# Keys from raw transposed tokens, and eight token staging buffers in the first groups, in a fused attention and expert layer

### What is the reference?

```python
def attn(x, Wq, Wk, Wv, Wfc, bfc, gamma, beta):   # x: layernormed tokens, (4, 8192, 1024)
    q, k, v = x @ Wq, x @ Wk, x @ Wv
    scores = q @ k.T / 32, causal
    out = softmax(scores) @ v
    out = layer_norm(out + v, gamma, beta)
    return out @ Wfc + bfc

def ffn(x, ...):                                  # x: layernormed
    base = x @ base_W.T + base_b
    shared = (x @ shared_A.T) @ shared_B.T
    gate = softmax(x @ router_W.T + router_b)     # top 2 of 6, rank-16 experts
    return base + shared + routed

x = x + _layernorm(attn(_layernorm(x), ...))
x = x + _layernorm(ffn(_layernorm(x), ...))
```

### Which lines change?

Superblocks 0 to 3 keep their normalized, transposed keys. From superblock 4 on the stage "pt" is gone. The host hands over the tokens a second time, transposed (`xkt`, f32), and GpSimd issues one DMA per superblock from DRAM to DRAM ("kc") that converts them to bf16 in `kscr`. They are raw, neither centred nor scaled: Wk is centred row by row when it is loaded, so that the mean of a key drops out of the scores, 1/32 is folded into `wa`, and 1/sigma of a key is the per-partition scale of the exp. The queries of these groups still need normalized transposed tokens: their 1/sigma and mean/sigma go through a small DRAM tensor (`rscr`), come back broadcast over the partitions ("rl"), and GpSimd multiplies and subtracts them on the f32 transposed tokens ("xq", twice a group). Odd groups visit superblocks in the order g-1, g, g-2, ... instead of g, g-1, ....

Up to the last weight row, loads use 8 staging buffers (3 of `xs`, 2 of `xb`, and `av`, `hT`, `sq`, which are idle then) and are issued by SyncE; later loads use the 3 of `xs` and stay with GpSimd. The load order follows `ORDER`. Stores of superblocks 0 to 3 move to groups 2 and 3 ("ds").

```diff
@@ schedule
 def kbs_of(g):
     kbs = list(range(g + 1))
-    return kbs[::-1] if g % 2 == 1 else kbs
+    if g % 2 == 0:
+        return kbs
+    kbs = kbs[::-1]
+    return [kbs[1], kbs[0]] + kbs[2:]
@@ prep_of
     if g == 2:
-        return sb(3) + w_entries(nth("wf"))
+        return ([[("ds", 0, 0)]] + xe(sbt(3), own(4)) + [[("ds", 0, 1)]]
+                + w_entries(nth("wf")) + kc(4))
     if g == 3:
-        return sb(4) + w_entries(nth("bw") + [NTH["lb", 0]])
+        return ([[("ds", 0, 2)]] + xe(other(4), own(5)) + [[("ds", 0, 3)]]
+                + w_entries(nth("bw") + [("lb", 0)]) + kc(5))
     if g == 4:
-        return sb(5, 6)
+        return kc(6) + xe(other(5), own(6), other(6))
     if g + 2 < NG:
-        return sb(g + 2)
+        return kc(g + 2) + xe(own(g + 2), other(g + 2))
@@ steps of a group
+            if NDIR <= g + 1 < NG:
+                if n == len(steps) // 4:
+                    out.append(("rl", g + 1, 0))
+                for u in range(2):
+                    if n == (u + 2) * len(steps) // 4:
+                        out.append(("xq", g + 1, u))
@@ staging slots
+        s = n % XSE if n < NEARLY else (n - NEARLY) % XS     # XSE = 8, XS = 3
@@ SyncE
+                for n in range(XSE):
+                    load(e, n)
...
+                    elif stage == "rl":
+                        e.wait_ge(rs_out[g % 2], 16 * (k // 2 + 1))
...
+                        e.dma_start(out=tmp[:], in_=rscr[g:g + 1].rearrange(
+                                "a k p -> a (k p)").broadcast_to([128, 512])
+                                ).then_inc(rb_in, 16)
@@ GpSimd
+                    elif stage == "kc":
+                        e.dma_start(out=kscr[ms],
+                                    in_=dr["xkt"][ms]).then_inc(kc_done[ms], 16)
+                    elif stage == "xq":
...
+                        e.wait_ge(xq_in, 16 * (n + 1))
+                        e.wait_ge(rb_in, 16 * (g + 1 - NDIR))
...
+                        e.tensor_mul(out=x3, in0=x3,
+                                     in1=row(u)).then_inc(xqm_rdy, 1)
+                        e.wait_ge(xqm_rdy, n + 1)
+                        e.tensor_sub(out=xh[:, o:o + D].rearrange(
+                                "p (c q) -> p c q", c=NCH),
+                            in0=x3, in1=row(2 + u)).then_inc(xq_rdy, 1)
@@ ScalarE, step S
                         e.activation(out=pt_ap(m, lo),
                                      in_=bank_of(b)[:, lo:256],
-                                     func=AF.Exp, scale=SCALE,
+                                     func=AF.Exp,
+                                     scale=(1.0 if kt < 4 * NDIR
+                                            else rk[:, kt:kt + 1]),
                                      bias=cst[:, 1:2]).then_inc(free[b], 1)
@@ VectorE, load of Wk
-                            e.tensor_copy(out=wfc[:, c * D:(c + 1) * D],
-                                          in_=xs_ap(ms)).then_inc(
-                                              xs_free[ms % XS], 1)
+                        e.bn_stats(out=st_n[:, 0:6], in_=x[:, 0:512])
+                        e.bn_stats(out=st_n[:, 6:12], in_=x[:, 512:1024])
+                        e.drain()
+                        e.bn_aggr(out=st_n[:, 12:14], in_=st_n[:, 0:12])
+                        e.drain()
+                        e.tensor_scalar(
+                            out=wfc[:, ms * D:(ms + 1) * D], in0=x,
+                            scalar1=st_n[:, 12:13], scalar2=None,
+                            op0=ALU.subtract).then_inc(xs_free[SLOT[n]], 1)
@@ TensorE, queries
                             else:
-                                e.wait_ge(xh_in[g % YR], 16 * (g // YR + 1))
+                                e.wait_ge(xq_rdy, 2 * (g + 1 - NDIR))
```

More of the change, by code:

```diff
@@ L28 @@
 XS = 3
+XSE = 8
+AV_SLOT, HT_SLOT, SQ_SLOT = 5, 6, 7
 XB = 2
@@ L34 @@
 NH = 113
[L38 to L49, removed]
+SRCS = {"wq": "wqt", "wk": "wkt", "wv": "wv", "wf": "wfc", "bw": "basewt", "x": "xkv"}
 EPI = [[], ["h0"], ["h1"], ["h2"], ["h3"], ["ss"], ["a0"], ["a1"], ["v0"], [],
        ["x0", "a2"], ["n0", "a3"], ["r0", "v1"], ["m0"], ["x1", "t0"],
-       ["n1"], ["r1"], ["m1"], ["t1"], ["s"], ["gt"], [], ["w"], ["f0"],
+       ["n1"], ["r1"], ["m1"], ["t1"], ["s"], ["gt"], [], [], ["w"], ["f0"],
        ["f1", "u0"], [], ["o0", "f2"], ["f3", "u1"], [], ["o1"]]
@@ L82, in x_entries @@
         for lag, st in ((3, "pt"), (2, "pb"), (1, "pr"), (0, "pa")):
-            if 0 <= k - lag < n:
+            if 0 <= k - lag < n and (st != "pt"
+                                     or tiles[k - lag] < 4 * NDIR):
                 e.append((st, 0, tiles[k - lag]))
@@ L94, in w_entries, with own, other @@
         if k >= 1:
-            e.append(("wd", 0, items[k - 1]))
+            e.append(("wd",) + items[k - 1])
         if k < n:
-            e.append(("ws", 0, items[k]))
+            e.append(("ws",) + items[k])
         out.append(e)
     return out
+def own(s):
+    return [4 * s, 4 * s + 2]
+def other(s):
+    return [4 * s + 1, 4 * s + 3]
 def prep_of(g):
-    nth = lambda k: [NTH[k, c] for c in range(NCH)]
-    sb = lambda *k: x_entries([4 * i + j for i in k for j in range(4)])
+    nth = lambda k: [(k, c) for c in range(NCH)]
+    xe = lambda *t: x_entries(sum(t, []))
+    kc = lambda s: [[("kc", 0, s)]]
+    sbt = lambda s: [4 * s + j for j in range(4)]
     if g == 0:
-        return sb(1)
+        return xe(sbt(1))
     if g == 1:
-        return sb(2) + w_entries(nth("wv"))
+        return xe(sbt(2)) + w_entries(nth("wv"))
     if g == 2:
-        return sb(3) + w_entries(nth("wf"))
+        return ([[("ds", 0, 0)]] + xe(sbt(3), own(4)) + [[("ds", 0, 1)]]
+                + w_entries(nth("wf")) + kc(4))
     if g == 3:
-        return sb(4) + w_entries(nth("bw") + [NTH["lb", 0]])
+        return ([[("ds", 0, 2)]] + xe(other(4), own(5)) + [[("ds", 0, 3)]]
+                + w_entries(nth("bw") + [("lb", 0)]) + kc(5))
     if g == 4:
-        return sb(5, 6)
+        return kc(6) + xe(other(5), own(6), other(6))
     if g + 2 < NG:
-        return sb(g + 2)
+        return kc(g + 2) + xe(own(g + 2), other(g + 2))
     return []
@@ L122, in schedule @@
     out = []
-    for c in range(2 * NCH):
-        out.append(("pc", 0, c))
+    for c in range(NCH):
+        out += [("pc", "wq", c), ("pc", "wk", c)]
     out.append(("A0", 0, 0))
@@ L128, in schedule @@
         out.append(("A1", 0, k))
[L129 to L130 removed]
+        if k:
+            out.extend(xe[k - 1])
     out.append(("xh", 0, 0))
@@ L179, in schedule @@
                 out.extend(prep.pop(0))
-            if g and n == len(steps) // 2:
-                if g + 1 < NG:
-                    out.append(("xh", g + 1, 0))
+            if g and g + 1 < NDIR and n == len(steps) // 2:
+                out.append(("xh", g + 1, 0))
+            if NDIR <= g + 1 < NG:
[4 more added lines that the diff above has]
+                        out.append(("xq", g + 1, u))
         while held:
@@ L217, with item_of, stage_slots @@
 ORDER = schedule()
+XSEQ = [t for st, _, t in ORDER if st == "pa"]
+XPOS = {t: n for n, t in enumerate(XSEQ)}
+def item_of(tag):
+    if tag[0] in ("pa", "pb"):
+        return ("x", tag[2])
+    return (tag[1], tag[2])
+ITEMS = [item_of(tag) for tag in ORDER if tag[0] in ("pa", "pc", "ws")]
+NTH = {it: n for n, it in enumerate(ITEMS)}
+NEARLY = NTH["lb", 0] + 1
+def stage_slots():
+    slots, nth, after_, seen = [], [], {}, {}
+    for n in range(len(ITEMS)):
+        s = n % XSE if n < NEARLY else (n - NEARLY) % XS
+        if s in seen:
+            after_.setdefault(seen[s][-1], []).append(n)
+        nth.append(len(seen.setdefault(s, [])))
+        seen[s].append(n)
+        slots.append(s)
+    return slots, nth, after_, {s: len(v) for s, v in seen.items()}
+SLOT, SLOT_NTH, LOADS_AFTER, SLOT_USES = stage_slots()
 MBASE = [sum(4 * (k + 1) for k in range(g)) for g in range(NG)]
@@ L314, in kv_places @@
              if st == "AV"}
-    pt_at = {ms: n for n, (st, g, ms) in enumerate(ORDER) if st == "pt"}
+    pb_at = {ms: n for n, (st, g, ms) in enumerate(ORDER) if st == "pb"}
+    ds_at = {s: n for n, (st, g, s) in enumerate(ORDER) if st == "ds"}
+    kc_at = {s: n for n, (st, g, s) in enumerate(ORDER) if st == "kc"}
     at, last = {}, 0
     for kb, s, used in KV_LOADS:
-        last = max(last, av_at[used], pt_at[4 * kb + 3])
+        last = max(last, av_at[used], pb_at[4 * kb + 3], kc_at.get(kb, 0),
+                   ds_at.get(s, 0))
         at.setdefault(last, []).append((kb, s, used))
@@ L421, in build @@
         bfc_in = sem("bfc_in")
-        xs_in = [sem(f"xs_in{b}") for b in range(XS)]
-        xs_free = [sem(f"xs_free{b}") for b in range(XS)]
+        xs_in = [sem(f"xs_in{b}") for b in range(XSE)]
+        xl_in = [sem(f"xl_in{b}") for b in range(XS)]
+        xs_free = [sem(f"xs_free{b}") for b in range(XSE)]
         wq_rdy = sem("wq_rdy")
         wk_rdy = sem("wk_rdy")
+        lb_in = sem("lb_in")
```

(152 more changed lines are left out.)

164 lines of the change are left out of this document (102 added, 62 removed).

### Where does the old version spend its time?

The page is one execution under the profiler, slowest core; times in us unless marked ns, Lnnn a source line. Parts: engine busy times, 40 slices in busy tenths (PEclk is TensorE's granted clock), DMA queues, the critical chain, the costliest instruction groups (busy, mean ns, idle before and its releaser), DMA issues.

```text
span 1732.6 us, 39703 instructions; the slowest of 8 cores (1708.8 to 1732.6 us)
## 1 busy us (share of the span) xinstructions
PE 1536.7 (89%) x13316; PEld 1230.8 (71%) x13316; DVE 786.2 (45%) x1627; ACT 724.4 (42%) x1654; POOL 125.7 (7%) x226
## 2 busy tenths in 40 slices
PE   4765559798989999999999999999999999999984
PEld 1454447576867878778787787888788788778862
DVE  1543635553635454462626444435443533343343
ACT  2446465433434435343444443444344333333432
POOL 3111111000000000000010000010000000000000
PEclk9987889899999999999999999999999999999997
DMA  7565675845464558484683792695585177447610
GB/s 205 168 201 152 183 182 168 222 147 147 150 216 157 197 168 265 141 264 151 198 245 142 233 318 70 214 298 160 197 275 212 74 260 246 153 159 254 236 58 25
DMA packets 71778, 325.31 MB, mean 188 GB/s; under 512 B 9135, under 2 KB 9263, under 8 KB 49056
## 3 DMA queue, kind: packets, MB, share of 16 engines
q1 hardware_dynamic: 39168, 209.73, 37.0%
q0 software_dynamic: 32416, 113.03, 21.1%
HBM read 262.78 MB, written 58.20 MB: 185 GB/s over the span
## 4 chain that ended last, share of the span: by engine, by line
PE 73%; DMA 8%; DVE 6%; ACT 5%; issue 4%; DVEq 3%; ACTq 1%; POOL 0%; SPq 0%; POOLq 0%
PE psS L1306 22%; PE psO L1331 22%; PE psE L1468 6%; PE psE L1351 6%; PE psE L1408 6%; PE psE L1282 5%; DMA s_xs<-xkv 2%; DMA vscr<-s_xk 1%; PE psE L1255 1%; DMA s_xs<-wkt 1%; DMA s_xs<-wfc 1%; DVEq L1017 1%; DMA s_xs<-wqt 1%; PE psE L1479 1%; PE psE L1437 1%
## 5 line engine op out<-in xcount | busy, mean ns | idle before, releaser
L1306 PE MATMUL psS<-s_qp,s_ktile 128*128 128x256 bf16 (+1 forms) x4352 | 554.9, 272 | 37.2 <-ACT s_ptb L774 21.9
L1331 PE MATMUL psO<-s_ptb,s_vtile 128*128 128x256 bf16 (+1 forms) x4352 | 560.2, 273 | 24.8 <-DVE s_ptb L1007 18.4
L1306 PEld LDWEIGHTS psS<-s_qp,s_ktile 128*128 128x128 bf16 x4352 | 413.7, 99 | 117.6 <-issue 43.9
L1331 PEld LDWEIGHTS psO<-s_ptb,s_vtile 128*128 128x128 bf16 x4352 | 420.4, 99 | 80.9 <-issue 27.9
L774 ACT ACTIVATE s_ptb<-psS,s_cst 128x256 bf16<-128x256 f32 (+1 forms) x544 | 253.4, 468 | 345.5 <-PE psS L1306 325.2
L1027 DVE TENSOR_TENSOR s_acc<-s_acc,s_ptb 128x256 f32<-128x256 f32 (+1 forms) x528 | 220.3, 417 | 303.6 <-ACT s_ptb L774 258.2
L1071 DVE SCALAR_TENSOR_TENSOR s_av<-psE,s_sc_a,s_cbc 128x512 f32<-128x512 f32 x60 | 45.1, 752 | 161.7 <-PE psE L1408 161.3
L1468 PE MATMUL psE<-s_bw,s_xnT 128*128 128x512 bf16 x488 | 117.1, 383 | 1.5 <-ACT s_xnT L855 1.5
L1408 PE MATMUL psE<-s_wfc,s_hT 128*128 128x512 bf16 x480 | 113.4, 379 | 2.1 <-DVE s_cbc L959 2.1
L1351 PE MATMUL psE<-s_yb,s_wv 128*128 128x256 bf16 x960 | 114.6, 273 | 0.0
L1351 PEld LDWEIGHTS psE<-s_yb,s_wv 128*128 128x128 bf16 x960 | 93.8, 98 | 10.9
(11 more groups left out here) (183 smaller groups left out, 1250.4 us busy)
## 6 DMA issues: line engine op xcount, KB each, us to landing
s_ktile<-kscr SPq DMA_DIRECT2D x84, 1024.0 KB, 6.8
s_vtile<-vscr SPq DMA_DIRECT2D x84, 1024.0 KB, 10.0
s_xs<-xkv POOLq DMA_DIRECT2D x64, 512.0 KB, 6.6
s_xb<-xq POOLq DMA_DIRECT2D x32, 512.0 KB, 7.8
out<-s_xb POOLq DMA_DIRECT2D x32, 512.0 KB, 4.0
vscr<-s_xk SPq DMA_DIRECT2D x48, 256.0 KB, 8.7
kscr<-s_ks SPq DMA_DIRECT2D x48, 256.0 KB, 7.1
yscr<-s_xh POOLq DMA_DIRECT2D x15, 512.0 KB, 3.5
```

The source lines that it names most:

```text
L1306: mm = e.matmul(out=bank_of(b)[:, lo:256], lhsT=ktile[:, ko:ko + 128], rhs=qp[:, qo + lo:qo + GQ], start=c == 0, stop=c == NCH - 1)
L1331: mm = e.matmul(out=psO[:, c * GQ + lo:(c + 1) * GQ], lhsT=vtile[:, vo:vo + 128], rhs=pt_ap(m, lo), start=ms == 0 and c % 2 == 0, stop=las ...
```

### How fast was the old version?

| | before |
|---|---|
| time, median of 3 | 1731.94 us |
| the profiled execution's own time | 1734.17 us |
| its span, core 0 | 1732.6 us |
| PE busy / DVE / ACT / POOL | 1536.7 / 786.2 / 724.4 / 125.7 us |
| mean granted TensorE clock, core 0 | 0.965 of full |
| DMA moved | 325.31 MB, mean 188 GB/s |
| chain that ended last: PE / DMA / DVE / ACT / issue | 73% / 8% / 6% / 5% / 4% |

### What did the forecast say?

The prediction took TensorE as the bound from about 400 us, and staging buffers feeding DVE and ACT as limiting before 300 us. It summed 1732 - 30 (transposes) - 10 (stalls) - 37 (early loads) = 1655 us, range 1622 to 1695.

### Faster or slower?

The edit cost 0.96% of the run time.

The changed kernel takes 1750.64 us (median of 4, 1746.23 to 1754.57) against 1733.14 us of before in the same comparison: a ratio of 1.0096, 95% interval 1.0063 to 1.0129. It is slower by about 17 us, where 1655 us was forecast. In some executions, whatever the kernel, the cores of one die or of both show a lower granted clock and take some per cent longer; such executions are left out of the ratios and of the medians here.

What follows compares the result with a forecast made beforehand.

Steps and rivals of the forecast that it cites:

- TensorE binds from about 400 us on: From about 400 us TensorE limits the kernel: busy 391 of 400 us between 800 and 1200 us.
- the vanished transposes of 48 tiles: Removing these transposes saves TensorE about 30 us; after 300 us, 344 of the 384 take 27.0 us.
- 10 us of stalls: Of 16.6 us of TensorE idle before the transposes after 300 us, 10 us counted as won.
- eight buffers win about 37 us in the first groups: In the first groups eight staging buffers let loads run ahead, instead of three feeding DVE and ACT: about 37 us won.
- the net term: Early gain of 37 us: about 11 Wq/Wk, half of 32.4 normalization wait, some 10 Wv, Wfc and base_W.
- the faster loads: Wq and Wk, 8.4 MB, load in 32 us at 266 GB/s instead of 44 us at 205: about 11 us won.
- the converting copies, the f32 query loads and GpSimd's arithmetic: Added work sharing DMA engines at 0.65 and using GpSimd; issued a group ahead, so put at no cost.
- the strongest way to a slower time: In-order GpSimd holds back token loads, some 8 us in each of 12 groups: about 1745 us; slower given 0.04.

### Why was the prediction wrong?

The time of the changed kernel was forecast at 1655 us, with 0.94 for faster, and came out at 1750.6 us, slower than before by 1.0096. The main cause is one transfer that the sum did not contain. Twelve times a core stores four numbers for each of 128 tokens transposed, as 512 dense writes of 4 bytes, and for some 10 us after them other packets slow down, on this core and on the others: 445 to 534 packets of at most 8 KB a core took over 2 us, where before 12 to 40 did and 309 ns is usual for 8 KB. With that store replaced by four rows of constants, all else and all waits in place, the kernel took 1691.3 us, a ratio of 0.9773 to before. With an extra 512 writes of 4 bytes beside those four rows, into a tensor that nobody reads, it took 1690.4 us, 0.978, when they lay 64 bytes apart, and 1767.9 us, 1.0204, when they lay dense. The dense writes cost about 56 us of the changed kernel (1.0096 - 0.9773, of 1733 us); the interval of the 0.9773 is 0.9691 to 0.9855, so this can be 15 us off either way.

Point by point; a group is 256 queries, and group g attends over superblocks 0 to g of 512 tokens:

- That TensorE binds from about 400 us on, and that the vanished transposes of 48 tiles are worth 30 us busy and 10 us of stalls: the mechanism held. With the small writes out, groups 5 to 15, in which 36 of the 48 tiles had been transposed, took 1288 us in place of 1320, 32 us less, and TensorE was busy for 1240 of the 1267 us from 350 to 1617 us. With the writes spread they took 1297 us, so the gain is known to some 10 us only. With the dense writes in they took 1308 us: 20 us were given back there.
- That eight buffers win about 37 us in the first groups: the size of the net term was off. One step of its sum does not come out either: it gave the 8.4 MB of Wq and Wk 44 us at 205 GB/s, but that is 41 us, which leaves 9 us for the faster loads in place of 11. Measured, group 0 ended 9 us earlier (85 in place of 94). The lead at the end of group 2 was 13 us, and without the small writes it was 14 us at the end of group 4. The buffers alone did bring what was hoped: with three in place of eight, and the small writes as 16-byte rows in both, the end of group 15 moved back by 39 us (ratio 1.0077 in place of 0.9825). But with three buffers the rest of the change was slower than before: group 2 ended at 221 us in place of 205, and group 4 at 372 in place of 344. It puts two more tiles into group 2, and two converting copies and all superblock stores into groups 2 and 3, beside the weight loads. Which of these costs most was not separated.
- That the converting copies, the f32 query loads and GpSimd's arithmetic come at no cost: this is the step that failed. The row factors that this arithmetic needs go through DRAM, and that transfer, only 24 KB a core in the whole kernel, was given no term. It cost about 56 us. Neither its bytes nor its number of packets tells of that, but the addresses do. By duration it stood out at once in the trace after: 21.6 us from issue to landing for 2 KB. The arithmetic itself was not free either: it held VectorE for 33 to 50 us on a core, with an effect on the kernel that was not measured.
- That the strongest way to a slower time would be GpSimd holding back token loads in order, at 1745 us: the time was close by luck, and not for its reason. Nor do its own terms give it: 12 groups of 8 us on top of 1732 - 40 us, less any early gain up to 37 us, are 1751 us or more. After 300 us VectorE waited 34.0 us for token loads in the changed kernel (19.1 us before), and the chain from 160 to 350 us runs over transfers already issued, not over loads that GpSimd had yet to issue. With GpSimd's order and arithmetic unchanged, and only the writes' addresses spread, the kernel was 2.2% faster than before.
- The superblock stores in SyncE's queue, which the forecast did not name: with them moved to GpSimd's queue the kernel took 1751.2 us (1.0111), no gain.

Most of the loss by group 4 fell where stores and loads met the slow packets in a crowd: in groups 2 and 3 SyncE issues a small store, then two stores of 1 MB; behind the first of these come six loads of 512 KB, which landed after some 30 us. Without the small writes group 3 took 63 us in place of 83 and group 4 78 in place of 83.

By the ends of groups the kernel without small writes is 14 us ahead at the end of group 4 and wins 32 us more by group 15: 1733 - 14 - 32 = 1687 us (1691 measured). The forecast had 77 us in place of these 46, and nothing in place of the 56 that the dense writes add. These sizes are read from the same runs, so this is an account of the miss and no further proof.

### What carries over to other kernels?

Look at the pieces of each new transfer and at where they land, not only at its bytes: a store that transposes small numbers into DRAM can slow every other transfer, on the other cores too. Keep the layout in which a partition's numbers lie together and turn it on the reading side: here a 16-byte row in place of four writes of 4 bytes gave 47 us back in a few lines. Or give each small write its own stretch of DRAM: 64 bytes for each took the whole cost away, though this was tried only on writes that nobody reads. And when a change frees TensorE but a stretch gets longer, look for a DMA share near 1 with few GB/s: then each packet is slow, and here another issuing queue did not mend it.

### What did the runs show of the hardware?

Dense writes of 4 bytes to DRAM slow other DMA packets, by their addresses and not by their number: 12 x 512 of them on each core cost 73 us more dense than 64 bytes apart, with equal packets. The 4-byte packets themselves are short, 9 ns at the median in the records; it is packets of 2 to 8 KB that take over 2 and up to 9.4 us, mostly within 12 us after the writes. They do so on all cores: 1726 of 3899 slow packets lie near the small writes of other cores alone. Writes of 16 bytes, still dense, kept a part of it (38 to 117 slow packets a core). The Trainium skill, "DMA: Bandwidth & Descriptors", section "Specifications", says that a transfer under 512 B makes the engine do a read-modify-write. That would burden both kernels alike; the measurement decides, and here small writes 64 bytes apart left the time where it was without them (0.978 and 0.9773 of before). Collisions of writes within one short stretch of DRAM would explain this, but that was only argued. Going from 4 to 64 bytes also spreads one store from 2 KB to 32 KB, the distance at which the effect ends was not measured, and what the cores share that stalls is open.

GpSimd's arithmetic holds VectorE. VectorE's addition of the row sums (128x256) took 492 ns on average in the changed kernel and 425 ns before, and the trace after tells why. On each core 27 to 35 of the 496 additions overlap one of GpSimd's 48 elementwise operations of 2.35 us; these take 1651 to 1928 ns on average, up to 3.0 us, and all others 425 ns. That is 33 to 50 us of VectorE's time on a core. VectorE was busy for 48% of the span, and what this cost the kernel was not measured. ScalarE's exp (128x256) with a scale for each partition took 564 ns, with a constant scale 474 ns in the same kernel and also before.
